# Four score banks, two banks for the maxima, and one written table for the order of 96 score units

## The chip, the cores and the metric

The kernel runs on one Trainium2 chip with 8 cores. Each core computes four of the 32 batches with no exchange between cores. The metric is the device time in microseconds of the slowest core; lower is better.

## What is computed

```python
x = x + tanh(g_xattn[0]) * xattn(layernorm(x), ctx, ctx, Wq, bq, ..., Wo, bo)   # x (32, 56, 128), ctx (32, 1500, 96)
x = x + tanh(g_ffn[0])   * moe(layernorm(x), Wg, bg, W1, b1, W2, b2)
# xattn: 16 heads of 8 columns, softmax over the 1500 context rows
attn = softmax(einsum('bhqd,bhkd->bhqk', q, k) * 8 ** -0.5)
out  = einsum('bhqk,bhkd->bhqd', attn, v)  ... @ Wo + bo
# moe: 8 experts of 512 hidden units (exact gelu), the two best gates of a token kept and normalised
```

All data is fp32. Per core: 4 batches, 56 queries each, 1500 keys each, then 224 tokens through all 8 experts.

## The kernel before, in words

Each engine has its own instruction list, run in order; semaphores join them. The work is split into 96 score units, 24 for a batch. A unit `(b, t, n)` is one block of 125 keys (t, 12 of them) against half of the heads (n, the first 12 units of a batch n=0, the last 12 n=1).

- **Scores** (`score_unit`, L1102 to L1122): TensorE makes two matmuls of 224 columns into one PSUM bank, `scores_ps[:, u % 2]`. ScalarE takes the exponential of the bank into SBUF (L721). With two banks, unit u waits for the exponential of u-2.
- **Weighing** (`value_unit`, L1124 to L1138): groups of six units (GROUP) are multiplied with the values into `pv_ps`, 48 small matmuls a group, right after score unit 6, 12, 18 and so on. Five slots of probabilities (LAG = 10 units) hold the exponentials until then.
- **Maxima** (`max_job`): a softmax needs the maximum of each row, which is found ahead: the scores of a whole batch are made a second time with queries on partitions (84 matmuls of 500 columns in four batches) and VectorE reduces them (L782). Nearly all jobs are pairs, two matmuls into two banks of `prep_ps` (four banks in all, so two pairs in flight) and one reduction of 1000 columns. After the pairs of a half batch, the maxima are negated (L795), transposed by TensorE into the bank `misc_ps` (`row_job`, L1074) and copied as one extra row into `q_quad` by ScalarE (L651; batch 0 by VectorE, L802). Score units of that half wait for the row.
- **Keys and values** (`key_job`, `value_job`): projected by TensorE into one bank, nearly always `misc_ps`. Keys are copied by ScalarE (L638), split into a high and a low part by GpSimd (L531 and L543; for batch 0 ScalarE makes the high part, L630), and spread to the score layout by DMAs that SyncE issues (L428, 12 for a batch, more for batch 0). For batches 2 and 3 ScalarE also rounds the context (`round_ctx`, L660).
- **The second layer**: the first two batches' tokens go through output projection, layer norm, gates and the hidden layer of the experts (`hidden`, L1207, eight matmuls for an expert) among the score units of batches 2 and 3; `keep_hidden` (L925) moves a bank of hidden units to SBUF. The rest, from `transpose_heads(1)` on, is the tail: products L1223 and hidden L1207 of the second half.
- **misc_ps** is one bank that keys, values, rows and the small jobs take in turn; each waits (`claim`) until its predecessor there was read.

What runs behind which score unit ("step" 0 to 23 of a batch) is set by constants such as `NEXT_STEPS`, `KEY_STEPS` and `HIDDEN_STEPS`; every engine walks the same list `jobs_after(u)`. SyncE issues, after the first keys: keys of batch 1, context of batch 3, keys of batch 2, keys of batch 3, W1, W2.

Of the kernel before, what the change touches and what calls it, by code (L numbers as in the profile page):

```python
# [8 lines left out]
ALU = mybir.AluOpType  # L9
# [39 lines left out]
def gated_xattn_moe(nc, x, ctxT_in, key_in, query_in, later_in, W1, W2, out):  # L49
# [27 lines left out]
    LAG = 2 * SLOTS  # L77


    PAIRS_OF_MAX = [(m, m + 2, g, g + 1) for g in range(NG) for m in range(0, MH, 2)]  # L80
    FIRST_PAIRS = len(PAIRS_OF_MAX)
    PAIRS_OF_MAX += [(MH, MH + 2, g, g + 1) for g in range(NG)] + [(MT - 1, MT, 0, 2), (MT - 1, MT, 2, NG)]
    NP = len(PAIRS_OF_MAX)

# [3 lines left out]
             ("key", 1, 0), ("row", 0, 0), ("key", 1, 1)]  # L88
    FRONT_BANKS = {("key", 0, 0): "pv", ("key", 0, 1): "second", ("key", 0, 2): "pv", ("value", 0, 1): "pv",
                   ("key", 1, 0): "first", ("key", 1, 1): "pv", ("key", 1, 2): "pv",  # L90
                   ("value", 1, 1): "pv"}
# [8 lines left out]
    ACC_STEP, HEADS_STEP, PROJECT_STEP, TOKENS_STEP = 3, 6, 8, 14  # L100
    LOGITS_STEP, GATES_STEP, BIAS_STEP = 3, 18, 20
    HIDDEN_STEPS = (7, 10, 13, 16, 21)
    CTX_STEPS = {0: (6, 9, 12), 1: (6, 9, 12)}
    GW = SL * TP
    GATE_STEPS = 16
    assert KT * KP == NK and MT * P == HQ and TILES * TP == TOK and TP == 2 * NQ

    with ExitStack() as stack:
# [9 lines left out]
        scores_ps = psum("scores_ps", [P, 2, 512])  # L118
        prep_ps = psum("prep_ps", [P, 4, 512])
# [183 lines left out]
        steps = {}  # L303
        for b in range(B):
            for step in range(STEPS):
                steps[b, step] = []
        steps[0, 1].append(("key", 1, 2))
        for i, step in enumerate(OWN_STEPS):
            steps[0, step].append(("max", 0, FIRST_PAIRS + i))
        for b in range(B):  # L310
            if b + 1 < B:
                for i, step in enumerate(NEXT_STEPS):
                    steps[b, step].append(("max", b + 1, i))
                steps[b, ROW_STEPS[0]].append(("row", b + 1, 0))
            if b >= 1:
                for i, step in enumerate(LATE_STEPS):
                    steps[b, step].append(("max", b, len(NEXT_STEPS) + i))
            steps[b, ROW_STEPS[1]].append(("row", b, 1))
            if b + 2 < B:
                for g, step in enumerate(KEY_STEPS[b]):  # L320
                    steps[b, step].append(("key", b + 2, g))
            for g, step in enumerate(VALUE_STEPS.get(b, ())):
                steps[b, step].append(("value", b + 1, g))
        for b, step, name in ((2, ACC_STEP, "acc"), (2, HEADS_STEP, "heads"), (2, PROJECT_STEP, "project"),
                              (2, TOKENS_STEP, "tokens"), (3, LOGITS_STEP, "logits"), (3, GATES_STEP, "gates"),
                              (3, BIAS_STEP, "biases")):
            steps[b, step].append((name,))
# [9 lines left out]
        row_order = [job[1:] for job in order if job[0] == "row"]  # L337
        assert max_order == [(b, i) for b in range(B) for i in range(NP)]
        assert row_order == [(b, n) for b in range(B) for n in range(2)]
        for kind in ("key", "value"):  # L340
            assert [job[1:] for job in order if job[0] == kind] == [(b, g) for b in range(B) for g in range(NG)]
# [17 lines left out]

        bank_wait = {}  # L360
        bank_read = {"misc": (q_copied[1], 1), "pv": None, "first": (q_mix_copied, 1), "second": None}
        for job in order:
            if job[0] not in ("max", "query", "select"):
# [16 lines left out]
        def max_banks(b, i):  # L380

            m0, m1, g0, g1 = PAIRS_OF_MAX[i]
            first = 2 * ((NP * b + i) % 2)
            return prep_ps[:, first:first + (m1 - m0) * (g1 - g0)]
# [9 lines left out]
        def weighed_after(u):  # L394

            return range(u - GROUP, u) if u and u % GROUP == 0 else ()

        def second_bank(k):

            return prep_ps[0:TP, k if k < 4 else k % 2, 0:D]  # L400

        def hidden_bank(t, e):

            if t == 0 or e % 4 >= 2:
                return prep_ps[:, e % 4]
            return scores_ps[:, e % 4]
# [4 lines left out]
        def _(sp):  # L411
# [67 lines left out]
        def _(pool):  # L479
# [6 lines left out]
            def spread_heads(b, n):  # L486
# [3 lines left out]
                if b >= 2:  # L490
                    pool.wait_ge(max_reduced, NP * (b - 1))
# [29 lines left out]
            def split_high(b, g):  # L521
                i = NG * b + g
                pool.wait_ge(k_full_ready, i + 1)
                if b >= 2 and g == 0:
# [5 lines left out]
                    pool.wait_ge(max_reduced, NP * (b - 1))  # L530
# [4 lines left out]
            def split_low(b, g):  # L535
                i = NG * b + g
                tiles = slice(GT * g, GT * g + GT)
                if b == 0:
                    pool.wait_ge(first_h_ready, g + 1)
                    pool.wait_ge(k_full_ready, i + 1)  # L540
                else:
                    pool.wait_ge(k_h_ready, i - NG + 1)
# [37 lines left out]
            for g in range(NG):  # L580
                split_high(1, g)
                split_low(1, g)
# [8 lines left out]
            ctx_low(2, 1)  # L591
            split_high(2, 0)
# [5 lines left out]
            for n in range(2):  # L598
                spread_heads(2, n)
            spread_quads(2)  # L600
            ctx_low(3, 0)
            ctx_low(3, 1)
            split_high(3, 0)
# [5 lines left out]
            for n in range(2):  # L609
                spread_heads(3, n)  # L610
# [10 lines left out]
        def _(act):  # L621
# [3 lines left out]
            def key_job(b, g):  # L625
# [3 lines left out]
                if b == 0:  # L629
                    nc.scalar.activation(key_h[0][:, GT * g:GT * g + GT],  # L630
                                         bank[:, 0:CK].rearrange("c (t p) -> c t p", p=KP),
                                         ACT.Copy).then_inc(first_h_ready, 1)
                    if g == 0:
                        copy_xnT(1)
                else:
# [43 lines left out]
            def do(job):  # L679
# [4 lines left out]
                elif job[0] == "row" and job[1] >= 1:  # L684
                    row_job(*job[1:])

# [28 lines left out]
            for u, (b, t, n) in enumerate(units):  # L715
# [5 lines left out]
                nc.scalar.activation(prob_of(u), scores_ps[0:KP, u % 2, 0:HALF], ACT.Exp, scale=SCALE  # L721
# [4 lines left out]
                if step in CTX_STEPS.get(b, ()):  # L726
                    round_ctx(b + 2, CTX_STEPS[b].index(step))
                for job in jobs_after(u):
                    do(job)
                if step == 0 and b > 0:  # L730
                    finish_acc(b - 1)
# [29 lines left out]
        def _(dve):  # L761
# [13 lines left out]
            def max_job(b, i):  # L775
                m0, m1, g0, g1 = PAIRS_OF_MAX[i]
                if b >= 1 and i in (0, FIRST_PAIRS):

                    dve.wait_ge(neg_max_ready, 2 * b - (i == 0))
                dve.wait_ge(max_scored, NP * b + i + 1)  # L780
                part = part_max[:, m0:m1, g0] if m1 - m0 == 2 else part_max[:, m0, g0:g1]
                nc.vector.reduce_max(part, max_banks(b, i)[:, :, 0:CK], AX_X).then_inc(max_reduced, 1)  # L782
                if i in (FIRST_PAIRS - 1, NP - 1):
# [586 lines left out]
```

## Time and profile before

| what | value |
|---|---|
| median of 3 runs | 140.53 us (140.1 to 140.84) |
| the profiled execution | 140.59 us, span of its slowest core 138.7 us |
| spans of the eight cores | 137.3 to 138.7 us |
| granted TensorE clock | 1.00 on all cores (full speed, 2.4 GHz) |
| PE, PE weight load, DVE, ACT, POOL busy | 94%, 81%, 60%, 62%, 41% |

The profile is of one execution on the slowest core. PE is TensorE, DVE VectorE, ACT ScalarE, POOL GpSimd, SPq the DMA queue of SyncE. Matmuls overlap one another, so a matmul's own duration is longer than the time by which it moves the next one back; the chain of work shows the latter.

### The profile page before, as it was taken

To read this page: it belongs to the slowest core of one execution; us is meant where nothing else is said; L and a number is where in the kernel's file an instruction comes from. 1 tells how busy PE (TensorE), PEld (TensorE's weight loads), DVE (VectorE), ACT (ScalarE), POOL (GpSimd) and SP (SyncE) were. 2 spreads that over 40 slices of the span, in tenths; PEclk is the share of its full clock that TensorE was granted. 3 is DMA by queue.
4 is the path that set the end of the run, shared out by engine and by line. 5 is a ranking of instruction groups with operands and counts; after the bars stand their busy time and mean duration, and the time that the engine had idled before them with its cause. 6 is when DMAs were issued, how large, how long until landed. Compare 5 with 4: busy or idle time off the path is not lost.

```text
span 138.7 us, 3776 instructions; the slowest of 8 cores (137.3 to 138.7 us)
## 1 busy us (share of the span) xinstructions
PE 130.3 (94%) x1508; PEld 111.7 (81%) x1508; DVE 82.6 (60%) x152; ACT 85.5 (62%) x175; POOL 56.9 (41%) x73
## 2 busy tenths in 40 slices
PE   6899999989999989999997999999989999999992
PEld 6667769868877968888776888787878999999992
DVE  6749857654764626466582875856822456567442
ACT  3366667796856769768665566865845792336400
POOL 7469699799997034999600100004000001400000
PEclk9999999999999999999999999999999999999999
DMA  4982495899999997004998999910000000000000
GB/s 124 177 227 59 100 211 121 185 223 217 215 189 185 197 253 199 0 5 83 198 237 181 227 292 295 344 39 0 0 5 0 5 0 5 0 0 17 0 5 19
DMA packets 5632, 16.77 MB, mean 121 GB/s; under 512 B 1327, under 2 KB 2956, under 8 KB 5614
## 3 DMA queue, kind: packets, MB, share of 16 engines
q1 hardware_dynamic: 5214, 15.68, 47.9%
q10 hardware_dynamic: 400, 0.85, 2.5%
q8 instruction: 12, 0.20, 0.6%
q14 instruction: 6, 0.05, 0.1%
HBM read 7.15 MB, written 0.11 MB: 52 GB/s over the span
## 4 chain that ended last, share of the span: by engine, by line
PE 68%; SPq 11%; ACT 6%; DMA 5%; issue 4%; DVE 3%; POOL 1%; ACTq 0%; POOLq 0%
PE scores_ps L1120 15%; PE pv_ps L1135 14%; SPq L428 11%; PE prep_ps L1223 10%; PE prep_ps L1207 8%; PE prep_ps L1063 8%; PE misc_ps L1085 4%; ACT prob_all L721 3%; DMA keys<-key_h 3%; PE scores_ps L1207 3%; DMA x_nat<-x_dram 2%; DVE part_max L782 2%; ACT q_quad L651 1%; PE misc_ps L1040 1%; POOL key_l L543 1%
## 5 line engine op out<-in xcount | busy, mean ns | idle before, releaser
L782 DVE TENSOR_REDUCE part_max<-prep_ps 128x2 f32<-128x1000 f32 (+1 forms) x44 | 50.1, 1151 | 26.4 <-PE prep_ps L1063 26.1
L721 ACT ACTIVATE prob_all<-scores_ps 125x448 f32<-125x448 f32 x96 | 49.2, 543 | 19.4 <-PE scores_ps L1120 16.9
L1120 PE MATMUL scores_ps<-q_quad,keys 97*125 97x224 f32 x192 | 39.3, 295 | 2.3 <-ACT prob_all L721 0.8
L1120 PEld LDWEIGHTS scores_ps<-q_quad,keys 97*125 97x125 f32 x192 | 30.2, 187 | 12.3 <-issue 5.6
L1063 PE MATMUL prep_ps<-key_h,q_h 128*128 128x500 f32 x84 | 27.3, 402 | 0.0
L1135 PE MATMUL pv_ps<-prob_all,val_gelu 125*17 125x112 f32 x768 | 21.8, 260 | 0.6 <-issue 0.6
L1135 PEld LDWEIGHTS pv_ps<-prob_all,val_gelu 125*17 125x17 f32 x768 | 17.5, 97 | 2.6 <-ACT prob_all L721 0.8
L543 POOL TENSOR_TENSOR key_l<-key_full,key_h 128x500 fp32r<-128x500 f32 x12 | 15.1, 1258 | 1.1 <-ACT key_full L638 0.4
L483 POOL TENSOR_TENSOR rstd<-var_eps,minus_half 112x1 f32<-112x1 f32 x4 | 2.2, 550 | 30.7 <-DVE var_eps L767 30.7
L1063 PEld LDWEIGHTS prep_ps<-key_h,q_h 128*128 128x128 f32 x84 | 13.0, 191 | 1.7 <-issue 1.1
L1207 PE MATMUL prep_ps<-x2T,w 128*128 128x112 f32 x96 | 12.6, 275 | 0.0
L1207 PEld LDWEIGHTS prep_ps<-x2T,w 128*128 128x128 f32 x96 | 11.7, 192 | 0.2 <-issue 0.2
L516 POOL TENSOR_TENSOR lexp<-euler,logit 112x8 f32<-112x8 f32 x2 | 3.3, 1650 | 20.4 <-DVE logit L867 20.4
L553 POOL TENSOR_TENSOR ctx_l<-ctx_gelu,ctx_h 97x500 fp32r<-97x500 f32 x6 | 7.5, 1252 | 9.2 <-ACT ctx_h L660 9.2
L1085 PE MATMUL misc_ps<-query_w,ctx_gelu 97*125 97x128 f32 x80 | 10.6, 274 | 0.1
L1085 PEld LDWEIGHTS misc_ps<-query_w,ctx_gelu 97*125 97x125 f32 x80 | 9.8, 187 | 0.5 <-DVE x2T L849 0.3
L531 POOL TENSOR_TENSOR key_h<-key_full,zero 128x500 fp32r<-128x500 f32 x9 | 9.2, 1018 | 0.1
L506 POOL TENSOR_TENSOR q_quad<-q_mix,query_w 96x224 fp32r<-96x224 f32 x16 | 8.5, 558 | 1.1 <-ACT q_mix L706 1.1
L925 DVE TENSOR_TENSOR ctx_gelu<-prep_ps,later 128x448 f32<-128x448 f32 x8 | 5.0, 624 | 6.3 <-PE prep_ps L1207 6.2
L917 DVE SCALAR_TENSOR_TENSOR x_out<-prep_ps,gates_all,x_out 112x128 f32<-112x128 f32 x16 | 5.6, 349 | 5.3 <-PE prep_ps L1223 5.2
L665 ACT ACTIVATE val_gelu<-misc_ps 125x512 f32<-125x512 f32 x10 | 6.0, 598 | 4.4 <-PE misc_ps L1085 4.4
L1223 PE MATMUL prep_ps<-w,ctx_gelu 128*112 128x128 f32 x64 | 7.9, 273 | 0.0
(124 smaller groups left out, 155.0 us busy)
## 6 DMA issues: line engine op xcount, KB each, us to landing
keys<-key_h SPq DMA_DIRECT2D x28, 187.5 KB, 4.1
w<-W_dram SPq DMA_DIRECT2D x8, 512.0 KB, 11.0
keys<-key_l SPq DMA_DIRECT2D x14, 187.5 KB, 4.0
ctx_gelu<-ctxT_dram SPq DMA_DIRECT2D x2, 562.5 KB, 8.5
keys<-key_h SPq DMA_DIRECT2D x12, 62.5 KB, 2.3
ctx_gelu<-ctxT_dram SPq DMA_DIRECT2D x3, 187.5 KB, 4.7
ctx_gelu<-ctxT_dram ACTq DMA_DIRECT2D x1, 562.5 KB, 5.5
keys<-key_l SPq DMA_DIRECT2D x6, 62.5 KB, 2.7
```

The lines of the kernel that those rows point to most:

```text
L428: sp.dma_start(keys[n * QR:(n + 1) * QR, b % 2, g, tiles].bitcast(F32), part[g * QR:(g + 1) * QR, tiles].bitcast(F32)).then_inc(copied, 16)
L506: last = nc.gpsimd.tensor_tensor(out=q_quad[b % 2][0:3 * QR, g].rearrange("p (h q) -> p h q", q=NQ), in0=q_mix[:, g:g + 1, tokens].to_broa ...
L531: nc.gpsimd.tensor_tensor(out=key_h[b % 2][:, GT * g:GT * g + GT].rearrange("c t p -> c (t p)"), in0=key_full[:, i % NG], in1=zero[:].to_b ...
L543: nc.gpsimd.tensor_tensor(out=key_l[b % 2][:, tiles].rearrange("c t p -> c (t p)"), in0=key_full[:, i % NG], in1=key_h[b % 2][:, tiles].re ...
L721: nc.scalar.activation(prob_of(u), scores_ps[0:KP, u % 2, 0:HALF], ACT.Exp, scale=SCALE).then_inc(exp_done, 1)
L782: nc.vector.reduce_max(part, max_banks(b, i)[:, :, 0:CK], AX_X).then_inc(max_reduced, 1)
L1063: last = mm(banks[:, k, 0:CK], q_h[b % 2][:].rearrange("p h q -> p (h q)")[:, m * P:(m + 1) * P], key_h[b % 2][:, GT * g:GT * g + GT], sta ...
L1085: last = mm(bank[0:KP, t * D:(t + 1) * D], ctxT[b % 2][:, GT * g + t], wv_rows, start=True, stop=True)
L1120: last = mm(scores_ps[0:KP, u % 2, (g % 2) * QN:(g % 2 + 1) * QN], keys[0:KS, b % 2, g, t], q_quad[b % 2][0:KS, g], start=True, stop=True)
L1135: last = mm(pv_ps[VW * j:VW * j + VC, r * PQ:(r + 1) * PQ], val[b % 2][:, t, J * r + j, :], prob_of(u)[:, j * PQ:(j + 1) * PQ], start=(t = ...
L1207: last = mm(bank[:, sl * TP:(sl + 1) * TP], w1[:, e, sl * P:(sl + 1) * P], x2T[:, t * TP:(t + 1) * TP], start=True, stop=True)
L1223: last = mm(second_bank(k), gelu[t][:, e, sl * TP:(sl + 1) * TP], w2[:, e, sl * D:(sl + 1) * D], start=(sl == 0), stop=(sl == SL - 1))
```

## The change

PSUM has eight banks. Before: two for scores, four for maxima, `pv_ps`, `misc_ps`. Now: four for scores, two (`max_ps`) for maxima, `pv_ps`, `misc_ps`. Unit u waits for the exponential of u-4. The six pairs ahead of the first score unit stay pairs (one of each two uses score banks 2 and 3, free at that time); all other maxima become single jobs, 72 of one matmul and one reduction of 500 columns, each waiting for the reduction two singles earlier. Hidden banks of the first half are two instead of four.

All orders are in one table, `WORK`: 24 strings for each batch, one letter for a job that follows that score unit (m maximum, r row, k key, v value, w weigh a group, h hidden, c round, g gates, a, d, p, y, t, l, s, b the small jobs). The groups are weighed up to five units later than before (LAG is still 10). ScalarE makes the high part of batch 1's keys too (three more copies), GpSimd three fewer. GpSimd spreads the heads of batches 2 and 3 ahead of the key splits. W1 is loaded ahead of the keys of batch 3.

```diff
+    SB = 4
+    EARLY = 5
+    SECOND_MAX = [(m, m + 1, g) for g in range(NG) for m in range(MH, MT)]
+    MAX_JOBS = [[(m, m + 2, g) for g in range(NG) for m in range(0, MH, 2)] + SECOND_MAX]
+    MAX_JOBS += [[(m, m + 1, g) for g in range(NG) for m in range(MH)] + SECOND_MAX] * (B - 1)
+    KEYS_BY_ACT = 2
-    OWN_STEPS = (0, 1, 3, 4, 5)
-    NEXT_STEPS = (9, 11, 13, 15, 17, 19, 21, 23)
-    LATE_STEPS = (1, 3, 5)
-    ROW_STEPS = (22, 8)
-    KEY_STEPS = {0: (10, 14, 16), 1: (10, 14, 16)}
-    VALUE_STEPS = {0: (2, 3, 5), 1: (2, 4, 20), 2: (10, 16, 20)}
...
-    HIDDEN_STEPS = (7, 10, 13, 16, 21)
-    CTX_STEPS = {0: (6, 9, 12), 1: (6, 9, 12)}
+    WORK = [
+        ("mmvm", "m", "m", "mkmm", "", "m", "", "mvmc", "", "mrmwc", "m", "", "mk", "m", "m", "vc", "mmwm",
+         "mk", "m", "", "m", "r", "m", "mwmm"),
+        ("k", "m", "w", "", "m", "mv", "mc", "m", "vmcmwmr", "m", "", "mckm", "mwm", "mkm", "", "", "", "mmk",
+         "m", "mvm", "m", "r", "mw", "m"),
+        ("", "m", "wmm", "vm", "", "m", "a", "m", "mwdm", "mr", "m", "p", "", "mm", "wm", "", "", "m", "m",
+         "yr", "mw", "tm", "m", ""),
+        ("l", "m", "w", "vg", "m", "m", "vm", "", "", "", "wr", "hg", "", "gw", "g", "", "g", "h", "hs", "",
+         "w", "", "", "hbh")]
-        scores_ps = psum("scores_ps", [P, 2, 512])
-        prep_ps = psum("prep_ps", [P, 4, 512])
+        scores_ps = psum("scores_ps", [P, SB, 512])
+        max_ps = psum("max_ps", [P, 2, 512])
...
+        for job, k in max_at.items():
+            if max_size(*job) == 2:
+                max_slot[job] = 2 * (k % 2)
+            else:
+                max_slot[job] = singles % 2
+                singles += 1
+            used = range(max_slot[job], max_slot[job] + max_size(*job))
+            max_free[job] = max(reader.get(slot, 0) for slot in used)
...
+            return scores_ps[0:TP, k, 0:D] if 2 <= k < 4 else max_ps[0:TP, k % 2, 0:D]
...
+            return max_ps[:, e % 2] if t == 0 else scores_ps[:, e % 4]
...
-            copy_keys(3)
             for n in range(4):
                 load_weights(W1, w1, n, w1_loaded)
+            copy_keys(3)
...
             for g in range(NG):
-                split_high(1, g)
                 split_low(1, g)
...
-                if NP * b + i >= 2:
-                    pe.wait_ge(max_reduced, NP * b + i - 1)
+                if max_free[b, i]:
+                    pe.wait_ge(max_reduced, max_free[b, i])
...
-                if u >= 2:
-                    pe.wait_ge(exp_done, u - 1)
+                if u >= SB:
+                    pe.wait_ge(exp_done, u - SB + 1)
...
                     if e == 0:
                         pe.wait_ge(w1_loaded, 16 * 4)
-                    if e < 4:
-                        pe.wait_ge(max_reduced, NP * B)
+                    if e < 2:
+                        pe.wait_ge(max_reduced, maxes_before(B))
                     else:
-                        pe.wait_ge(hidden_kept, e - 3)
+                        pe.wait_ge(hidden_kept, e - 1)
```

## Rows read from the trace of the kernel before

**Rows 1.** The page: busy time by engine, and the chain that ended last by engine.
```profile
PE 130.3 (94%) x1508; PEld 111.7 (81%) x1508; DVE 82.6 (60%) x152; ACT 85.5 (62%) x175; POOL 56.9 (41%) x73
...
PE 68%; SPq 11%; ACT 6%; DMA 5%; issue 4%; DVE 3%; POOL 1%; ACTq 0%; POOLq 0%
```

**Rows 2.** The chain in order of time: start us, us, what.
```profile
27.06 4.25 DMA keys<-key_h
...
31.83 1.27 PE pv_ps L1135 x48
...
49.90 0.56 issue
...
65.28 0.59 ACT q_quad L651
...
76.34 0.88 PE misc_ps L1085 x8
...
113.18 0.88 PE prep_ps L1207 x8
114.06 0.27 PE misc_ps L1154
```

**Rows 3.** PE in order of time: units 0 and 12, and a stretch without waits.
```profile
18.78 0.45 PE L1120 MATMUL scores_ps<-q_quad,keys 97*125 97x224 f32 x2
...
31.36 0.48 PE L1120 MATMUL scores_ps<-q_quad,keys 97*125 97x224 f32 x2 [0.46 <-DMA keys<-key_h]
...
56.15 0.48 PE L1120 MATMUL scores_ps<-q_quad,keys 97*125 97x224 f32 x2
56.46 0.62 PE L1063 MATMUL prep_ps<-key_h,q_h 128*128 128x500 f32 x2
56.92 0.38 PE L1120 MATMUL scores_ps<-q_quad,keys 97*125 97x224 f32 x2
57.14 0.40 PE L1040 MATMUL misc_ps<-ctx_h,wk_h 97*128 97x500 f32 x1
...
57.83 0.38 PE L1120 MATMUL scores_ps<-q_quad,keys 97*125 97x224 f32 x2
...
60.44 1.34 PE L1135 MATMUL pv_ps<-prob_all,val_gelu 125*17 125x112 f32 x48
```

**Rows 4.** Waits of the weight loads before a score unit: us in total, times, longest.
```profile
PEld scores_ps L1120 <- issue: 5.6, 19, 0.8
PEld scores_ps L1120 <- ACT prob_all L721: 2.9, 9, 0.6
```

**Rows 5.** Groups by line and shape: busy us, mean ns, idle before.
```profile
L721 ACT ACTIVATE prob_all<-scores_ps 125x448 f32<-125x448 f32 x96 | 49.2, 543 | 19.4 <-PE scores_ps L1120 16.9
L782 DVE TENSOR_REDUCE part_max<-prep_ps 128x2 f32<-128x1000 f32 x40 | 47.5, 1199 | 26.0 <-PE prep_ps L1063 25.7
...
L782 DVE TENSOR_REDUCE part_max<-prep_ps 128x1 f32<-128x500 f32 x4 | 2.7, 671 | 0.4 <-PE prep_ps L1063 0.4
...
L925 DVE TENSOR_TENSOR ctx_gelu<-prep_ps,later 128x448 f32<-128x448 f32 x8 | 5.0, 624 | 6.3 <-PE prep_ps L1207 6.2
```

**Rows 6.** PE and DVE in order of time, at one single maximum.
```profile
48.21 0.40 PE L1063 MATMUL prep_ps<-key_h,q_h 128*128 128x500 f32 x1
...
48.65 0.68 DVE L782 TENSOR_REDUCE part_max<-prep_ps 128x1 f32<-128x500 f32 x1 [0.40 <-PE prep_ps L1063]
```

**Rows 7.** Busy us (x count) of PE, PEld, DVE, ACT, POOL by stretch, then clock, DMA share, GB/s.
```profile
42.60:66.10 23.50, 22.50 (x301) 19.11 (x302) 12.91 (x14) 17.94 (x37) 14.75 (x17) 1.00 0.57 134
66.10:89.40 23.30, 21.69 (x301) 18.34 (x301) 15.10 (x25) 15.24 (x31) 2.42 (x5) 1.00 0.97 252
```

**Rows 8.** In order of time: POOL's last low parts of batches 2 and 3, SyncE between.
```profile
38.99 1.26 POOL L543 TENSOR_TENSOR key_l<-key_full,key_h 128x500 fp32r<-128x500 f32 x1
...
49.64 14.30 SPq L428 DMA_DIRECT2D keys<-key_h  x2
...
62.16 1.25 POOL L543 TENSOR_TENSOR key_l<-key_full,key_h 128x500 fp32r<-128x500 f32 x1
```

More of the change, by code:

```diff
@@ L301, in units_of @@
             return STEPS * (b + 1)
[L303 to L327, printed above, removed]
+        kinds = {
+            "m": [("max", b, i) for b in range(B) for i in range(len(MAX_JOBS[b]))][FIRST_PAIRS:],
+            "r": [("row", b, n) for b in range(B) for n in range(2)][1:],
+            "k": [("key", b, g) for b in range(B) for g in range(NG)][NG + 2:],
+            "v": [("value", b, g) for b in range(B) for g in range(NG)][NG:],
+            "w": [("weigh", k) for k in range(len(units) // GROUP - 1)],
+            "h": [("hidden", e) for e in range(EARLY)],
+            "c": [("round", b, g) for b in range(2, B) for g in range(NG)],
+            "g": [("gate", i) for i in range(3, GATE_STEPS, 3)],
+            "a": [("acc",)], "d": [("heads",)], "p": [("project",)], "y": [("apply",)], "t": [("tokens",)],
+            "l": [("logits",)], "s": [("gates",)], "b": [("biases",)]}
@@ L329, in jobs_after @@
+        taken = {letter: iter(jobs) for letter, jobs in kinds.items()}
+        steps = {(b, step): [next(taken[letter]) for letter in WORK[b][step]]
+                 for b in range(B) for step in range(STEPS)}
         def jobs_after(u):
@@ L336, in gated_xattn_moe @@
         max_order = [job[1:] for job in order if job[0] == "max"]
[L337 to L341, printed above, removed]
+        assert all(order.count(job) == 1 for jobs in kinds.values() for job in jobs)
+        late = list(range(EARLY, NE))
         def rows_of(b):
@@ L358, in read_of, with max_size, maxes_before @@
                     "biases": (biases_added, 1)}[job[0]]
+        def max_size(b, i):
+            return MAX_JOBS[b][i][1] - MAX_JOBS[b][i][0]
+        def maxes_before(b):
+            return sum(len(jobs) for jobs in MAX_JOBS[:b])
+        max_at = {job: k for k, job in enumerate(max_order)}
+        max_slot, max_free = {}, {}
+        reader, singles = {}, 0
+        for job, k in max_at.items():
[6 more added lines that the diff above has]
+            max_free[job] = max(reader.get(slot, 0) for slot in used)
+            for slot in used:
+                reader[slot] = k + 1
         bank_wait = {}
@@ L362, in gated_xattn_moe @@
         for job in order:
-            if job[0] not in ("max", "query", "select"):
+            if job[0] not in ("max", "query", "select", "weigh", "hidden", "round", "apply", "gate"):
                 bank = FRONT_BANKS.get(job, "misc")
@@ L591, in _ @@
             ctx_low(2, 1)
+            for n in range(2):
+                spread_heads(2, n)
             split_high(2, 0)
@@ L597, in _ @@
                 split_low(2, g)
-            for n in range(2):
-                spread_heads(2, n)
             spread_quads(2)
@@ L602, in _ @@
             ctx_low(3, 1)
+            for n in range(2):
+                spread_heads(3, n)
             split_high(3, 0)
@@ L685, in do @@
                     row_job(*job[1:])
+                elif job[0] == "round":
+                    round_ctx(*job[1:])
+                elif job[0] == "weigh" and GROUP * (job[1] + 1) % STEPS == 0:
+                    finish_acc(GROUP * (job[1] + 1) // STEPS - 1)
             act.wait_ge(key_w_loaded, 16)
@@ L1129, in value_unit @@
                     if b == 0:
-                        pe.wait_ge(*read_of(("value", 1, 1)))
+                        pe.wait_ge(*read_of(("key", 1, 1)))
                     pe.wait_ge(val_ones_ready, min(b + 1, 2))
@@ L1263, in do @@
                     row_job(*job[1:])
+                elif job[0] == "weigh":
+                    for v in range(GROUP * job[1], GROUP * (job[1] + 1)):
+                        value_unit(v)
+                elif job[0] == "hidden":
+                    hidden(0, job[1])
                 elif job[0] == "query":
```

172 lines of the change are left out of this document (78 added, 94 removed).

## The prediction, made before the changed kernel was run

> **What bounds the kernel now.** I read four views: the page for the engines, the chain in order of time, PE in order of time, and the waits. On the page PE is busy for 94% of the span, but that figure is inflated by overlapping matmuls; the chain says that PE holds 68% of it and SyncE's queue 11% [rows 1]. The chain shows where the kernel changes its bound. Up to 31.36 us it is SyncE issuing the key copies of batch 0 and the last copy's 4.25 us; there score unit 12 starts, and PE had waited 0.46 us for it [rows 2, 3]. From then on the chain is PE with small holes until the end. So I split the span in three: 31.4 us that no PE work shortens, 82.7 us from unit 12 to the end of the last hidden bank of the first half (114.06), and a tail of 24.6 us in which PE runs almost without a hole [rows 2].
>
> **What PE must do in the middle part.** Prices are the times by which one piece moves the next one back: a score unit 0.22 us, a pair of maxima 0.46 (56.46 to 56.92; 0.23 each), a key job 0.69 (57.14 to 57.83), a weighed group 1.27, a value job 0.88, an expert's hidden bank 0.88 [rows 2, 3]. A row of three or four matmuls of 128 columns I put at 0.40 (a value job's eight take 0.88, so four are 0.44 and three 0.33), and the 16 matmuls in the small jobs (two of them 4, the rest 1 or 2) at 1.8 together in the same manner. Left to do before, from unit 12 on: 84 scores 18.5, 15 groups 19.1, 59 maxima 13.6, 6 values 5.3, 5 keys 3.45, 6 rows 2.4, 8 hidden 7.0, small 1.8: 71.1 us. It took 82.7. **The holes are 11.6 us**, and they are all that this change can take. They are of known kinds: weight loads before score units waited 2.9 us for exponentials and 5.6 us for nothing named [rows 4]; behind each of the 15 weighed groups the next score unit costs 0.31 instead of 0.22 (56.15 to 56.46 against 56.92 to 57.14) [rows 3], 1.4 in all; a row's copy of 0.59 us stands in the chain before a batch's first unit, and a hole of 0.56 stands in the middle of one group [rows 2]. With two score banks, two units in a row without a job between them expose an exponential of 543 ns [rows 5] plus the two hand-overs.
>
> **Part by part.**
>
> *Work moved across 31.36 us.* The table puts 26 maxima, 5 values and 1 key (1,2) ahead of unit 12; before it was 25, 6 and 2. After unit 12 are left: one maximum less (-0.23), one value (+0.88) and one key (+0.69) more: 71.1 + 1.3 = 72.4 us. This is a loss, because PE waits for the same DMA either way: SyncE's list up to there is untouched. Ahead of unit 12 PE has 10.0 us of work from unit 0 on, which starts at 18.78 [rows 3], so it is there at about 29 to 31 and the start stays 31.4. The three extra copies of batch 1's high keys on ScalarE (0.59 each, like the row copy of about its size [rows 2]) delay the first exponentials by about 0.5 us each and lie in the same slack; if it were gone, they would cost up to 1.5.
>
> *Four score banks.* With my prices, over every four successive units after unit 12 PE has at least 1.34 us of work, and under 1.8 us in nine places only; ScalarE needs four exponentials in that time, by the bound 4 x 0.543 = 2.2 us if nothing overlaps [rows 5]. But it is behind only if the stretches around are dense too: per 12 units PE has 10.8, 11.2, 10.6, 9.5, 7.5, 9.3 and 9.0 us, ScalarE 5.2 to 6.5 of exponentials (at 0.43 overlapped, an estimate, or 0.543) and up to 4 of copies. So nearly all waits for exponentials should go. The groups are weighed later (behind units 9, 16, 23, 26, 32, 36, 46...), and exponentials 16, 22, 46, 82 wait for the group that follows their own score unit; four banks cover that, two would not.
>
> *Single maxima.* VectorE: a pair costs 1.199 us and two singles 1.342 [rows 5], 0.143 more for each of 33 pairs, 4.7 us in a whole run (singles that were single already stay). In the busiest stretch VectorE was busy for 15.1 of 23.3 us [rows 7]; it has room. What counts is the round trip: a single's matmul starts at 48.21, its reduction ends at 49.33 [rows 6], so the second next single may start about 1.2 us after it. In the written order the distance from a single to the second next is under 1.2 us four times, all ahead of unit 12, and 1.30 us or more behind it. I take nothing for it; the bounds are 0 and, if each of the 58 singles left had a wait like a group's (0.09), 5.2.
>
> The Trainium skill, TensorE: Matmul & The Clock Gate, section "The cost: per-tile semaphore tail", says that increments at the end of tiled matmuls go one after another at some 26 ns each. By that rule, an estimate from that page, 34 more increments would add 0.9 us and the sum would be 135.7; the rows have the single's successor at 0.24 (48.21 to 48.45) against half a pair's 0.23 [rows 3, 6], so at most 0.01 a job, and I take none.
>
> *Rows.* A row now stands three steps ahead of the units that need it, with maxima and a group between; before two steps. The hole at batch starts (0.59 of copy, less what overlaps; twice) goes. The same holds for the waits of `misc_ps`, but ScalarE may be up to four units behind, so I keep some holes there.
>
> *Keys and weights.* Key (2,2) goes from step 16 of batch 0 to unit 24, at about 42.5 us; with its copy and two GpSimd splits the last low part is there at about 46.3 instead of 40.25 [rows 8]. The copies then took until about 55 (SyncE's last issues of the batch began at 49.64 [rows 8]), so now until 61. Units 48 and 60 need the halves at 66 and 76: hidden, with 5 us or more to spare. W1 falls into a stretch where the DMA share was near nothing (it is 0.57 on the mean from 42.6 to 66.1, 0.97 after [rows 7]). Batch 3's last low part was there at 63.4 [rows 8] and stays; its copies land by 77 to 79, needed at 84.5. Cost nothing; without that cover one microsecond each.
>
> *The tail.* Two hidden banks instead of four: each hidden waits for the bank two earlier, and between lie 0.88 us of matmuls or more against 0.62 us of moving a bank away [rows 5]; the bank order of the products is the same. Nothing.
>
> **The sum.** Holes left: 1.4 behind groups; 1.3 for the small ones that even the calm stretch has (56.15 to 60.44 holds 4.1 us of work in 4.3, less the group's 0.09: 2.5% of 53); 0.6 like the hole at 49.90; 1.2 for claims and residual exponentials (between 0 and the 2.9 of now [rows 4]). That is 4.5. Middle part 72.4 + 4.5 = 76.9 instead of 82.7: **5.8 us gained**. Span 138.7 - 5.8 = 132.9; outside the span lie 140.59 - 138.7 = 1.9, so 134.8 us against a profiled 140.59 (median 140.53). A measurement here can tell about 0.5%, 0.7 us.
>
> **Rivals.**
> 1. *Half the holes stay* (13%). ScalarE is in line behind copies and finish steps, or the unnamed 5.6 us are not waits for exponentials but instruction supply [rows 4], which banks don't cure. Holes 8 to 10: 138.3 to 140.3. For it: the hole inside a group [rows 2]. Against: the unnamed waits stand before score units, 19 of them.
> 2. *Nothing changes* (6%). Holes of 10.5: what the loss of 1.3 and a new wait on singles take, four banks give: 140.5.
> 3. *Slower: each single drains PE.* PE waits at each single as it waits behind a group, 0.18 us of idle weight load rather than none. 58 x 0.18 = 10.4, so 145.2; it decides from 0.11 us a single on (6.5 us over my forecast). Against: the single at 48.21 moves its follower by only 0.24 [rows 6]. 8%.
> 4. *VectorE's fixed cost sets the pace.* If its round trip were 1.6 us instead of 1.2, 22 distances would be short, by 0.1 on the mean: 2.2 us, 137.0, inside the range; 3%. The Trainium skill, VectorE: DVE Perf Modes, section "The TRN2 errata", warns that many small tiles each pay the fixed cost; the 143 ns above are that cost here.
> 5. *Nearly no holes* (12%): 2 us left, 132.3.
> The forecast case, 133 to 137, has the remaining 58%.
>
> **Numbers.** 134.8 us; the range 132.0 to 139.2 leaves out rivals 2 and 3, the far end of rival 1 (3%) and that of rival 5 (3%), 20% in all. Faster by over 0.5% (below 139.8): 0.85; within: 0.07; slower: 0.08.
>
> **What would show it.** In the changed profile: unit 12 starts at 31.4 (a later start means that ScalarE's copies or the maxima ahead of it cost); the waits of score units for L721 fall from 2.9 to below 1 us and the unnamed ones to about 2.7 (15 groups of 0.18); unit 48 at about 66, unit 72 at 84 to 85, so that the gain comes behind unit 48 and not before it; the last hidden bank ends near 108.3; PE waits for reductions hardly at all and VectorE's L782 is busy for about 55 us (6 x 1.2 + 72 x 0.67); the tail stays 24.6. A DMA wait at unit 48, 60, 72 or 84, or waits on L782 in the chain, would make me wrong.

## The result, and the profile after

The changed kernel took 136.07 us (median of 4 runs, 135.11 to 137.34), the kernel before 140.69 on the same chip: ratio 0.966, 95% interval 0.959 to 0.974, 4.6 us less. The profiled execution took 136.18 us with a span of 134.3, so 1.9 us lie outside the span, as forecast. Where a die ran at a lower clock, ratios, intervals and counts of cores leave that execution out; medians keep it.

First the page: busy time by engine, and the chain that ended last by engine.

```profile
PE 127.0 (95%) x1508; PEld 111.3 (83%) x1508; DVE 85.8 (64%) x186; ACT 84.2 (63%) x178; POOL 54.0 (40%) x70
...
PE 75%; SPq 11%; DMA 3%; DVE 3%; issue 3%; POOL 1%; ACT 1%; POOLq 0%
```

Against [rows 1] ScalarE left the chain (6% to 1%) and PE filled it (68% to 75%). "issue", time in which nothing that the profile shows was awaited, kept 3 of its 4%. That is the line to follow. The chain in order of time (start us, us, what):

```profile
27.14 4.25 DMA keys<-key_h
31.43 0.48 PE scores_ps L1133 x2
...
33.05 0.23 PE max_ps L1076
33.50 0.23 PE max_ps L1076
...
35.50 1.27 PE pv_ps L1148 x48
...
68.66 0.22 PE misc_ps L1098 x2
68.88 0.69 issue
69.58 0.81 PE misc_ps L1098 x6
...
78.51 0.22 issue
...
86.81 0.70 issue
87.51 0.95 PE pv_ps L1148 x30
...
109.74 0.27 PE misc_ps L1167
```

Compare it with [rows 2]. Unit 12 starts at 31.43 behind the same DMA of 4.25 us, a group still costs 1.27, and the 0.59 us of the row's copy and the hole at 49.90 are gone. The middle part, from unit 12 to the end of the last hidden bank, shrank from 82.7 to 78.3 us (31.43 to 109.74); the tail behind it is 24.6, as before. But three new holes stand inside runs of matmuls that had already started: 0.69, 0.22 and 0.70 us.

The weight loads' and PE's waits (us in total, times, longest):

```profile
PEld pv_ps L1148 <- issue: 2.3, 5, 1.0
PEld scores_ps L1133 <- issue: 1.9, 7, 0.8
...
PEld max_ps L1076 <- DVE part_max L791: 1.3, 5, 0.3
PEld pv_ps L1148 <- ACT prob_all L734: 1.2, 5, 0.2
```

```profile
L1133 PEld LDWEIGHTS scores_ps<-q_quad,keys 97*125 97x125 f32 x192 | 30.1, 188 | 5.6 <-issue 1.9 <-DMA keys<-key_h 1.3 <-ACT prob_all L734 0.2
```

The second fence is the group by line and shape (busy us, mean ns, idle before). Score units no longer wait for exponentials: 0.2 us instead of 2.9, and the unnamed waits before them fell from 5.6 to 1.9 [rows 4]. The reductions, in the same view:

```profile
L791 DVE TENSOR_REDUCE part_max<-max_ps 128x1 f32<-128x500 f32 x72 | 46.5, 675 | 19.6 <-PE max_ps L1076 19.1
...
L791 DVE TENSOR_REDUCE part_max<-max_ps 128x2 f32<-128x1000 f32 x3 | 3.6, 1197 | 1.4 <-PE max_ps L1076 1.3
L791 DVE TENSOR_REDUCE part_max<-scores_ps 128x2 f32<-128x1000 f32 x3 | 3.6, 1197 | 0.1
```

Together 53.7 us against 50.2 before [rows 5].

The holes are not on every core. One value job on core 1, the slowest, in PE's order of time:

```profile
68.50 0.39 PE L1098 MATMUL misc_ps<-query_w,ctx_gelu 97*125 97x128 f32 x2
69.58 0.81 PE L1098 MATMUL misc_ps<-query_w,ctx_gelu 97*125 97x128 f32 x6 [0.69 <-issue]
```

The same job on core 0, and then the spans of all cores:

```profile
68.12 1.04 PE L1098 MATMUL misc_ps<-query_w,ctx_gelu 97*125 97x128 f32 x8
```

```profile
core 0: 131.5 us, clock 1.000
core 1: 134.3 us, clock 1.000
core 2: 131.7 us, clock 1.000
core 3: 132.8 us, clock 1.000
core 4: 132.9 us, clock 1.000
core 5: 133.1 us, clock 1.000
core 6: 131.3 us, clock 1.000
core 7: 133.3 us, clock 1.000
```

Cores 0, 2 and 6 run their matmuls through and end at 131.3 to 131.7; the other five have one to three such holes. Core 0's middle part is 75.8 us (31.04 to 106.81). The time is that of the slowest core, so the holes cost up to 2.8 us of a gain that the clean cores (those without such a hole) show in full.

### The profile page after: what moved, and what is told of

It is laid out like the page before. It is cut to its first block, busy times and chain, and to the rows that moved or that the text cites. A ratio compares the mean times of both kernels' runs of the same rounds, so it can differ in the third digit from the quotient of the medians.

```text
span 134.3 us, 3820 instructions; the slowest of 8 cores (131.3 to 134.3 us)
## 1 busy us (share of the span) xinstructions
PE 127.0 (95%) x1508; PEld 111.3 (83%) x1508; DVE 85.8 (64%) x186; ACT 84.2 (63%) x178; POOL 54.0 (40%) x70
## 4 chain that ended last, share of the span: by engine, by line
PE 75%; SPq 11%; DMA 3%; DVE 3%; issue 3%; POOL 1%; ACT 1%; POOLq 0%
PE scores_ps L1133 15%; PE pv_ps L1148 15%; SPq L438 11%; PE max_ps L1076 11%; PE max_ps L1236 9%; PE max_ps L1220 5%; PE scores_ps L1220 5%; PE misc_ps L1098 5%; DMA keys<-key_h 3%; DVE keys L969 2%; PE misc_ps L1087 2%; PE scores_ps L1236 1%; PE misc_ps L1053 1%; PE misc_ps L1054 1%; PE misc_ps L1056 1%
## 5 line engine op out<-in xcount | busy, mean ns | idle before, releaser
L791 DVE TENSOR_REDUCE part_max<-max_ps 128x1 f32<-128x500 f32 (+1 forms) x75 | 50.0, 695 | 21.0 <-PE max_ps L1076 20.4
L734 ACT ACTIVATE prob_all<-scores_ps 125x448 f32<-125x448 f32 x96 | 46.4, 550 | 13.5 <-PE scores_ps L1133 12.9
L1133 PE MATMUL scores_ps<-q_quad,keys 97*125 97x224 f32 x192 | 34.1, 280 | 1.1 <-DMA keys<-key_h 1.1
L1076 PE MATMUL max_ps<-key_h,q_h 128*128 128x500 f32 x78 | 31.4, 425 | 0.2
L1076 PEld LDWEIGHTS max_ps<-key_h,q_h 128*128 128x128 f32 x78 | 14.2, 191 | 3.9 <-issue 1.6
L928 DVE TENSOR_TENSOR ctx_gelu<-max_ps,later 128x448 f32<-128x448 f32 x8 | 5.0, 625 | 8.2 <-PE max_ps L1220 8.1
L541 POOL TENSOR_TENSOR key_h<-key_full,zero 128x500 fp32r<-128x500 f32 x6 | 6.1, 1021 | 5.7 <-ACT key_full L647 5.7
L1220 PE MATMUL max_ps<-x2T,w 128*128 128x112 f32 x64 | 8.3, 275 | 0.0
L920 DVE SCALAR_TENSOR_TENSOR x_out<-max_ps,gates_all,x_out 112x128 f32<-112x128 f32 x14 | 4.9, 350 | 5.3 <-PE max_ps L1236 5.2
L1220 PE MATMUL scores_ps<-x2T,w 128*128 128x112 f32 x64 | 7.9, 275 | 0.0
L1220 PEld LDWEIGHTS max_ps<-x2T,w 128*128 128x128 f32 x64 | 7.7, 192 | 0.2 <-issue 0.2
```

The source lines that it names most:

```text
L734: nc.scalar.activation(prob_of(u), scores_ps[0:KP, u % SB, 0:HALF], ACT.Exp, scale=SCALE).then_inc(exp_done, 1)
L791: nc.vector.reduce_max(part_max[:, m0:m1, g], max_banks(b, i), AX_X).then_inc(max_reduced, 1)
L1076: last = mm(banks[:, m - m0], q_h[b % 2][:].rearrange("p h q -> p (h q)")[:, m * P:(m + 1) * P], key_h[b % 2][:, GT * g:GT * g + GT], star ...
L1133: last = mm(scores_ps[0:KP, u % SB, (g % 2) * QN:(g % 2 + 1) * QN], keys[0:KS, b % 2, g, t], q_quad[b % 2][0:KS, g], start=True, stop=True)
L1220: last = mm(bank[:, sl * TP:(sl + 1) * TP], w1[:, e, sl * P:(sl + 1) * P], x2T[:, t * TP:(t + 1) * TP], start=True, stop=True)
```

## The experiments

### One look at each part: the banks, the singles, the side edits

The changed order with the wait of two banks:

```diff
-                if u >= SB:
-                    pe.wait_ge(exp_done, u - SB + 1)
+                if u >= 2:
+                    pe.wait_ge(exp_done, u - 1)
```

> The changed kernel with one wait put back: unit u waits for the exponential of u-2, although four banks are there. If the banks took the holes: every distance from a unit to the second next that has under about 1.0 us of PE work grows to that, 4 to 6 us in all behind unit 12, so 139 to 142 us, with waits of score units for the exponential back at 2.5 us or more. If the written order took them (groups later, jobs spread), the time stays within 1 us of the changed kernel, 136 to 137.

Measured: 143.59 us, ratio 1.020 [1.012, 1.028], slower than the kernel before. Its waits, and one unit in PE's order of time:

```profile
PEld scores_ps L1133 <- ACT prob_all L734: 8.8, 19, 0.6
PE scores_ps L1133 <- ACT prob_all L734: 4.5, 14, 0.5
```

```profile
55.73 0.48 PE L1133 MATMUL scores_ps<-q_quad,keys 97*125 97x224 f32 x2 [0.43 <-ACT prob_all L734]
```

The middle part is 85.7 us, 9.9 more than on a clean core of the changed kernel. The table puts units next to each other that the old constants kept apart; two banks cannot carry that order. The direction was expected, not the size. No run has the old constants with four score banks, so what the banks give without the new table stays open.

Three banks for scores and three for maxima, W1 early as in the changed kernel (the edit is shown at its repeat below):

> The changed kernel with three score banks and three for the maxima (unit u waits for u-3, a single for the reduction three singles back). If only the waits for exponentials count and three banks are enough to cover one copy of ScalarE, 136 to 137 us; if four are needed where ScalarE has copies in line, 137 to 138.5. If singles with two banks cost PE a wait at many places, this one is faster than the changed kernel by 0.5 to 1.5 us.

Measured: 136.96 us, 0.969 [0.963, 0.975]. Its profile mixes the bank's price with holes of up to 2.3 us and with a granted clock of 0.988 on cores 1 and 7, so nothing follows from it; the repeat has W1 behind the keys.

The kernel before, each pair reduced by two instructions of 500 columns:

```diff
-                dve.wait_ge(max_scored, NP * b + i + 1)
-                part = part_max[:, m0:m1, g0] if m1 - m0 == 2 else part_max[:, m0, g0:g1]
-                nc.vector.reduce_max(part, max_banks(b, i)[:, :, 0:CK], AX_X).then_inc(max_reduced, 1)
...
+                for k, (m, g) in enumerate(places):
+                    dve.wait_ge(max_scored, MN * b + 2 * i + k + 1)
+                    last = nc.vector.reduce_max(part_max[:, m, g:g + 1], max_banks(b, i)[:, k:k + 1, 0:CK], AX_X)
+                last.then_inc(max_reduced, 1)
...
```

> The kernel before, but with each pair reduced in two instructions of 500 columns, the first started when the first matmul is done; banks and order as before. It is the price of single reductions alone. My account: VectorE is busy for about 5.3 us more (50.2 to 55.5) and the kernel stays within 0.5 us of before, 140 to 141. If singles pace anything, it is 141.5 or more; if the earlier end of the first half helps, 139.5.

Measured: 141.04 us, 0.999 [0.994, 1.003]. All reductions by line and shape:

```profile
L783 DVE TENSOR_REDUCE part_max<-prep_ps 128x1 f32<-128x500 f32 x84 | 52.5, 673 | 24.7 <-PE prep_ps L1065 24.4
```

VectorE does 2.3 us more and each matmul now increments a semaphore, and neither shows. With four banks behind them, single reductions cost less than this run can tell, 0.5 us at most. Five of the eight cores of this profile have a hole of 0.95 to 1.37 us inside a group at 50 to 51 us, at the matmul where the kernel before has its 0.56: holes of this kind are not new with the change.

The side edits undone (W1 behind the keys of batch 3, batch 1's high keys by GpSimd, heads behind the key splits):

```diff
-    KEYS_BY_ACT = 2
+    KEYS_BY_ACT = 1
...
+            copy_keys(3)
             for n in range(4):
                 load_weights(W1, w1, n, w1_loaded)
-            copy_keys(3)
...
+                split_high(1, g)
...
-            for n in range(2):
-                spread_heads(2, n)
...
```

> The changed kernel with its side edits undone: W1 behind the keys of batch 3, batch 1's high keys made by GpSimd, heads of batches 2 and 3 spread behind the key splits. My account gives these edits nothing: 135.5 to 136.6. If the heads or W1 were on the path, a wait for q_h or for W1 appears at the first maxima of a batch or at the first hidden bank, and the time is 137 to 139.

Measured: 134.21 us, 0.952 [0.946, 0.958], against expectation below the changed kernel. All eight cores of the profile span 131.2 to 132.1, and no matmul run has a hole. One of the edits that I had priced at nothing costs over a microsecond.

### Which side edit makes the holes

The changed kernel again, as the control:

> The changed kernel itself, unaltered, on the chip of the next three, so that differences of one or two microseconds can be read: 135 to 137 us, with holes of 0.2 to 1.3 us inside runs of matmuls at about 68, 78 and 86 us on some of its cores.

Measured: 135.46 us, 0.963 [0.957, 0.968]; holes on cores 0 and 2, at 69.09 and 68.50. The two longest cores of this profile have other reasons: core 5 (133.6 us) was granted a clock of 0.987, and on core 7 (133.2) unit 12 started only at 32.87.

Only the order of W1 and the keys undone:

```diff
+            copy_keys(3)
             for n in range(4):
                 load_weights(W1, w1, n, w1_loaded)
-            copy_keys(3)
```

> The changed kernel with one edit undone: W1 is loaded behind the keys of batch 3 again. If the place of W1 makes the holes (the instruction block that TensorE needs next waits behind 2 MB of weights and the keys), they go: all cores within 1 us of each other and 134 to 134.8 us. If GpSimd's and ScalarE's share of the key splits makes the difference, this one stays at 135 to 137 with uneven cores.

Measured: 133.92 us, 0.954 [0.949, 0.959]. One hole of 0.15 us is left in eight cores; core 3 spans 133.3 because its unit 12 started at 32.95. SyncE's queue in the changed kernel (core 1) and then in this one (core 3):

```profile
57.05 3.70 SPq L450 DMA_DIRECT2D w<-W_dram  x4
...
74.17 3.79 SPq L450 DMA_DIRECT2D w<-W_dram  x4
```

```profile
57.84 7.92 SPq L438 DMA_DIRECT2D keys<-key_h  x2
...
75.00 6.56 SPq L450 DMA_DIRECT2D w<-W_dram  x8
```

With W1 early the large weight transfers start at 57, in the gap in which SyncE waits for keys. Two stretches on core 0, first of the changed kernel, then of this one (the last two figures are the DMA share and GB/s):

```profile
60.00:63.00 3.00, 3.00 (x25) 2.92 (x23) 2.58 (x5) 2.56 (x6) 2.92 (x3) 1.00 0.97 305
68.00:70.00 2.00, 2.00 (x19) 1.92 (x17) 1.78 (x3) 1.35 (x3) 0.00 (x0) 1.00 1.01 240
```

```profile
60.00:63.00 3.00, 3.00 (x24) 2.87 (x23) 2.57 (x5) 2.57 (x7) 2.84 (x4) 1.00 0.02 5
68.00:70.00 2.00, 2.00 (x16) 1.88 (x16) 1.38 (x3) 1.19 (x3) 0.00 (x0) 1.00 1.00 201
```

Where the holes stand, at 68 to 70, the DMA engines are full in both. What differs is the time before: from 60 to 63 they are full with W1 early and empty with W1 behind the keys.

The other two side edits undone, W1 left early:

```diff
-    KEYS_BY_ACT = 2
+    KEYS_BY_ACT = 1
...
+                split_high(1, g)
...
-            for n in range(2):
-                spread_heads(2, n)
...
```

> The changed kernel with the other two side edits undone and W1 left early: batch 1's high keys by GpSimd, heads spread behind the key splits. If W1's place is the cause, holes and uneven cores remain and the time is 135 to 137; if the splits are, 134 to 134.8.

Measured: 136.18 us, 0.965 [0.960, 0.971]; holes on six of eight cores (on one of them of 0.15 us at most), at 69 to 70, 78 to 80 and 86 to 87, up to 1.48 us. So of the side edits it is W1's place; the other two change nothing that these runs can tell (0.965 against 0.963).

W2 held back until score unit 79, W1 early:

```diff
+            sp.wait_ge(scored, 79)
```

> The changed kernel with W2 held back until score unit 78 is done (about 90 us). If transfers in flight delay the instruction blocks, the holes at about 78 and 86 us go and the one at 68 stays, the slowest core gains 0.5 to 1.5 us: 134.3 to 135.5 us. If the holes have nothing to do with transfers, they stay where they are.

Measured: 135.22 us, 0.961 [0.956, 0.966]. The holes at 78 and 86 are gone; the one at 68 to 69 stays, 0.38 us on three cores and 0.10 on three more; and where W2 now runs (issued from 88.25 on), a new one stands, here on core 0:

```profile
100.46 0.38 PE L1149 MATMUL pv_ps<-prob_all,val_gelu 125*17 125x112 f32 x5 [0.78 <-issue]
```

The holes move with the weight transfers, but not freely: they stand at the same instructions on every core and in every run, before the 765th, 898th and 1030th weight load of PE, and from one of these places to the next it is some 256 weight loads and matmuls. That looks like a list that arrives in blocks, and the traces have the packets of a queue that the profile calls "instruction", q8, 16 KB each. Take the time from the landing of the last such packet before a place to the start of the weight load ahead of it. In the profile of the changed kernel at the first place:

| core | packet landed before | hole in the weight loads |
|---|---|---|
| 4, 3, 7, 1 | 0.01, 0.32, 0.52, 0.85 us | 1.28, 1.05, 1.01, 0.78 us |
| 5, 0, 6, 2 | 1.38, 1.47, 1.72, 1.73 us | 0.19 us on core 5, else none |

The eight profiles with four score banks used four deep and the groups at their new places, W1 early or behind, have 192 such places on their cores. In 27 the packet landed less than 1.0 us ahead or after that weight load, and all 27 have a hole (0.16 to 1.59 us). In 146 it landed 1.4 us or more ahead, and none has one. The 19 between have 0 to 0.48. The new hole at 100 us fits too: its packet landed 0.20 us ahead. At the first place the packet landed 4.2 us ahead or more with W1 behind the keys, and 2.6 us at most with W1 early. The profile of the two-bank wait has W1 early too, but PE is slower, the packets land 2.3 us ahead or more, and it shows none of these holes.

How often the holes strike can be read from the spans of all cores in the executions counted (a late unit 12 or a lower clock on a single core makes a long span too): with W1 early 8 of 24 stay under 132.3 us (changed kernel), then 18 of 32, 19 of 40 and 21 of 40 (this section's three); with W1 behind the keys 29 of 32, 47 of 48, and below 38 of 40 and 21 of 24. That is 66 of 136 against 135 of 144.

### With W1 behind the keys: what the order and the fourth bank are worth

All four that follow have W1 behind the keys. The control ("the first of this call" in the expectations further down):

> The changed kernel with W1 behind the keys of batch 3, once more, as the measure for the next three on the same chip: 133.7 to 134.5 us, cores within 1 us of each other.

Measured: 134.09 us, 0.948 [0.942, 0.953]; spans 130.9 to 132.3, core 0's middle part 75.8 us (31.34 to 107.18).

The groups weighed where they were before the change, all else of the table as it is:

```diff
-        ("mmvm", "m", "m", "mkmm", "", "m", "", "mvmc", "", "mrmwc", "m", "", "mk", "m", "m", "vc", "mmwm",
-         "mk", "m", "", "m", "r", "m", "mwmm"),
+        ("mmvm", "m", "m", "mkmm", "", "m", "w", "mvmc", "", "mrmc", "m", "", "wmk", "m", "m", "vc", "mmm",
+         "mk", "wm", "", "m", "r", "m", "mmm"),
...
```

> As the one before, but each group of six is weighed where the old kernel did it, right behind unit 6, 12, 18 and so on (one of them one job later). The group then needs the exponential of the unit just before. If the later places in the written order carry part of the gain, TensorE waits about 0.2 to 0.5 us at most of the 15 groups: 136 to 140 us. If four banks alone carry it, 133.7 to 134.7.

Measured: 142.40 us, 1.008 [1.004, 1.013]: the whole gain is gone, 7.8 us in the middle part (83.6). I had named the wrong wait. The view of waits, and then one place in order of time:

```profile
PEld max_ps L1072 <- DVE part_max L787: 5.1, 11, 1.0
...
PE max_ps L1072 <- DVE part_max L787: 2.7, 7, 0.6
...
PEld pv_ps L1144 <- ACT prob_all L730: 0.9, 1, 0.9
```

```profile
53.05 0.70 PE L1072 MATMUL max_ps<-key_h,q_h 128*128 128x500 f32 x2
...
53.56 2.00 DVE L787 TENSOR_REDUCE part_max<-max_ps 128x1 f32<-128x500 f32 x3 [0.44 <-PE max_ps L1072]
...
54.39 0.46 PE L1072 MATMUL max_ps<-key_h,q_h 128*128 128x500 f32 x1 [0.64 <-DVE part_max L787]
```

The third single at 54.39 waits for the reduction of the first. A group of 1.27 us between singles was exactly what gave VectorE its time. Take the groups out from between them and two banks of maxima are too few, while the exponentials are as well covered as before but for the one wait of 0.9 us. In the chain the reductions L787 hold 4.3% of the span, 6.0 of the 7.8 us, and under half a per cent in the control; the rest is not split up further.

One value job of batch 1 done ahead of unit 12 again, where PE waits for the DMA anyway:

```diff
-        ("mmvm", "m", "m", "mkmm", "", "m", "", "mvmc", "", "mrmwc", "m", "", "mk", "m", "m", "vc", "mmwm",
+        ("mmvm", "m", "m", "mkmm", "", "m", "", "mvmc", "", "mrmwc", "m", "v", "mk", "m", "m", "c", "mmwm",
```

> As the first of this call, but the third value job of batch 1 runs behind unit 10 instead of behind unit 15, so in the wait for the keys of unit 12. My account of the work moved across 31.4 us says that it gives back up to 0.88 us: unit 12 starts at the same time or up to 0.3 us later and the end comes 0.5 to 0.9 us earlier, 133.0 to 133.5. If ScalarE behind it becomes late, no gain.

Measured: 0.951 [0.943, 0.959], the control's 0.948 within its interval; the three executions behind the ratio took 133.71, 134.37 and 135.56 us, the control's 133.62 to 134.82. There is no gain. On core 0 the middle part is 75.4 us, 0.4 less instead of 0.88; on core 2 it is 0.2 less, on cores 3 and 4 not shorter, and the other four cores have a hole of 0.15 to 0.45 us at 85 us, although W1 is behind the keys (the packet had landed 0.65 to 0.86 us ahead). The weight loads of core 0 in order of time, at the place that the value left:

```profile
34.71 0.19 PEld L1076 LDWEIGHTS max_ps<-key_h,q_h 128*128 128x128 f32 x1 [0.34 <-DVE part_max L791]
35.13 0.90 PEld L1148 LDWEIGHTS pv_ps<-prob_all,val_gelu 125*17 125x17 f32 x40 [0.23 <-ACT prob_all L734]
```

The job was the spacer of two singles; without it they wait for a reduction and the group for an exponential. So at least part of what the move saves is paid for at its old place.

Three score banks and three banks for maxima, the repeat:

```diff
-    SB = 4
+    SB = 3
...
-        scores_ps = psum("scores_ps", [P, SB, 512])
-        max_ps = psum("max_ps", [P, 2, 512])
+        work_ps = psum("work_ps", [P, 6, 512])
+        scores_ps, max_ps = work_ps[:, 0:SB], work_ps[:, SB:6]
...
-                max_slot[job] = singles % 2
+                max_slot[job] = singles % 3
...
```

> As the first of this call, but with three score banks and three for the maxima. If the fourth score bank is needed, waits for exponentials before score units come to about 1 us more in total: 134.7 to 135.5. If two banks for the maxima held TensorE back, it is faster by up to 1 us.

Measured: 137.21 us, 0.965 [0.958, 0.972]. A part of that is the clock: core 1 of the profile was granted 0.88 from 31 to 45 us and spans 135.5, while the six cores at full clock whose unit 12 was on time span 132.8 to 133.6. The waits of core 1:

```profile
PEld work_ps L1131 <- ACT prob_all L732: 2.3, 8, 0.4
...
PEld work_ps L1074 <- DVE part_max L789: 0.8, 4, 0.2
```

Waits for exponentials are back at 2.3 us, those for reductions fell from 1.4 in the control to 0.8. Core 0, at full clock, has a middle part of 77.7, 1.9 more than with four and two. That is the price of the swap in the changed order. A third bank for maxima by itself was not run; it saved 0.6 us of weight-load waits at most, so the fourth score bank is worth 1.9 to 2.5 us.

### The version that beats both

It is the changed kernel with W1 behind the keys of batch 3: 133.92 us, 0.954 [0.949, 0.959] of the kernel before, against 135.46 and 0.963 [0.957, 0.968] for the changed kernel on the same chip.

## Why the prediction was right, and which of its terms was mis-sized

**The time.** 134.8 forecast; 136.07 the median, inside the range and in the likeliest case (133 to 137). The mechanism held but for one step, below. The start stayed at 31.4, the tail at 24.6, and 1.9 us lie outside the span; the whole difference in the profiled execution (136.18) is in the middle part, 78.3 us against 76.9.

**The holes.** Forecast 4.5. With the forecast's own work of 72.4, a clean core has 3.4 (75.8) and the slowest 5.9 (78.3). The two errors have opposite signs. The 1.2 us for claims and residual exponentials was too much: score units wait 0.2 us for L734, while groups wait 1.2 of weight-load time for it, little of which reaches the chain. The 0.6 us "like the hole at 49.90" was too little: on core 1 the three holes that the chain names sum to 1.6 us, and its middle part is 2.5 longer than core 0's. All of it is lost at these three places, as the matmuls beside a hole are drawn out too: instruction by instruction core 1 is 0.4 us behind core 0 up to the first, 1.2 behind it, 1.8 behind the second and 2.9 behind the third, and steady between them.

**The step that failed** is "Keys and weights", which put W1 in a stretch where DMA had room and said "Cost nothing". The room was there: from 42.60 to 65.50 the DMA share rose from 0.57 [rows 7] to 0.75, and no score unit waited for a key.

```profile
42.60:65.50 22.90, 22.90 (x309) 20.09 (x308) 15.77 (x26) 17.50 (x37) 17.35 (x19) 1.00 0.75 172
```

But W1 ahead of the keys costs 1.5 us (135.46 against 133.92), by holes between matmuls of one run, 0.2 to 1.5 us each, on a set of cores that changes. Shown is that W1's place makes them and that holding W2 back moves them. What PE lacks there is, by all that the traces show, its next block of instructions. On core 1 the packet of the queue "instruction" was under way from 66.86 to 67.76 us, among transfers that took nearly all engines, and the hole began at 68.88. The view from 66 to 67:

```profile
q1 hardware_dynamic: 107, 0.39, 95.1%
q8 instruction: 1, 0.02, 5.7%
```

The 192 places of the experiments say when: a hole wherever that packet landed less than 1.0 us ahead, none from 1.4 us on. That is order in time and size, read from the traces; no run changed the stream of instructions alone, so why the packet comes late behind bulk loads stays argued. The kernel before has a hole of that kind too (0.56 inside a group [rows 2]): its packet landed 0.41 us ahead on that core, and 1.07 us or more ahead on the other seven, whose matmuls have no hole there. I had the hole in the sum but did not ask what would make more of them.

**Singles at no cost** held, for a narrower reason than I gave. With four banks they cost nothing that the interval can tell; with two only because the table keeps each single 1.30 us or more from the second next. PE waits 1.3 us of weight loads for L791, on five occasions. With the groups back at their old places the kernel loses 7.8 us, 6.0 of them reductions in the chain, beyond my upper bound of 5.2, which had assumed that the order stays.

**The semaphore rule.** A single in the chain takes 0.23 us (33.05, 33.50), half a pair's 0.46 [rows 3], and the increments of the split reductions changed nothing (0.999). The 26 ns per increment of the Trainium skill, TensorE: Matmul & The Clock Gate, section "The cost: per-tile semaphore tail", are for tiled matmuls; here the trace shows none of it, and 135.7 is nearer to the measured time for another reason. The Trainium skill, VectorE: DVE Perf Modes, section "The TRN2 errata", says of operands in SBUF that many small tiles each pay a fixed cost. These reductions read PSUM, and the rows have such a cost too: 2 x 675 - 1197 = 153 ns more for two singles than for a pair.

**Four score banks** did what the sum says: waits of score units for exponentials 2.9 to 0.2 us. That they need the order as much as the order needs them was not in the prediction: the order with a two-deep wait loses 9.9 us, the banks without the groups' places 7.8.

**Work moved across 31.36**, +1.3: priced, not measured by itself. Buying back one value of it brought 0 to 0.4 of 0.88 us on single cores and nothing in the time.

**Rows** held: the 0.59 us of copy no longer stands in the chain before unit 48. The signs by number, forecast and then measured on core 1: unit 12 at 31.4 (31.43), unit 48 at 66 (65.47), unit 72 at 84 to 85 (84.89), last hidden bank 108.3 (109.74), waits for L734 under 1 (0.2), unnamed ones 2.7 (1.9), reductions 55 us (53.7), tail 24.6 (24.6). The last 1.4 us fall behind unit 48, where the holes are; core 0, without them, is at unit 72 by 83.07.

**The rivals.** Half the holes stay: no, but the instruction supply that it named is where the missed time is. Nothing changes: no (its holes of 10.5 make 140.8 us, not the 140.5 of the text). Each single drains PE (145.2): no. VectorE sets the pace: not in this order, yes in the one with the groups moved. Nearly no holes (132.3): the clean cores come near, at 3.4 us of holes; with W1 behind the keys the kernel is at 133.9.

## What to carry to other kernels

A count of banks has a price only together with an order: before giving a bank from one use to another, compute for each bank the distance from a writer to the next writer of the same bank, and what work makes up that distance; then treat that work as pinned. A transfer moved into an idle stretch of DMA is not free because its data is early: look at every core for holes inside runs of matmuls, compare them with the packets of the queue "instruction", and keep bulk loads behind the transfers that are needed soon. Read the spread over the cores first, since the slowest one is the time.

## What the runs showed of the hardware

- PE can stop for 0.15 to 1.5 us in the middle of a run of matmuls that waits for no semaphore, at the same instructions each time, some 256 apart (68 to 70, 78 to 80, 85 to 87 us), but on other cores. It did so at all 27 places where the packet of the queue "instruction" landed less than 1.0 us ahead, and at none of 146 where it landed 1.4 us ahead or more. Moving 4 loads of weights in SyncE's list changed the share of core executions with a span under 132.3 us from 66 of 136 to 135 of 144.
- A bank of 500 columns goes round in 1.2 to 1.3 us: a matmul whose reduction starts 0.44 to 0.5 us after it, then 675 ns of reduction. At intervals of 1.30 us two banks are enough; where three singles stood together PE waited 0.64.
- Unit 12, which waits for a DMA, started between 30.2 and 31.8 us on 107 of the 112 cores profiled, with no edit to it but the value job moved ahead in one run, and between 32.4 and 33.0 on five, whose unit 0 had started 2 us late already (20.7 to 20.9 against 18.4 to 19.1): that much of a difference between single cores is nobody's doing.
